# Cross-attention and 4-bit feed-forward on one core: a normed sum that passes through DRAM in two halves

## Chip, core and metric

One core of one Trainium2 chip. The metric is the device time of one execution in microseconds (us). The kernel before takes 1448.23 us, the median of three runs (1447.91 to 1451.94).

## What is computed

For each of 32 batches (128 channels by 1024 positions, all in float32), with `x` the stream and `ctx` the context:

```python
qh = softmax(Wq @ layernorm(x), over the 64 dims of a head) * SCALE   # 8 heads
kh = softmax(Wk @ ctx, over the 1024 positions);  vh = Wv @ ctx
context = kh @ vh^T per head                                          # 64 x 64
out = Wo @ (context^T @ qh) + bo
x1 = x + out / max(||out||_channels, 1e-12) * g * sqrt(128)
w = dequantize_4bit(weight_q4, weight_scale)                          # 1024 x 1024
y = x1 + layernorm(x1) @ w^T + bias
```

## The kernel before, in words

One batch is one tile of 128 partitions (channels) by 1024 positions. Every float32 product is made of three products of a high and a low part (`three_passes`, L239 to L242: hi x hi, lo x hi, hi x lo). So each operand is split: ScalarE (ACT) writes the rounded high part (`hi_...`), and VectorE (DVE) or GpSimd (POOL) subtracts it for the low part (`lo_...`).

The kernel is a software pipeline, written out by hand: `pipeline` (L217) calls `iteration(t)` of each engine for t = -1 to 2, then a loop over t = 3 to 29 (27 passes of the same text), then t = 30 to 34. The `else` branch of each `iteration` is the pass of the loop. A call such as `blocks_x(-2)` does that step for batch t - 2. Each engine takes its steps in the order in which they are written; between engines there are only semaphores. All DMAs are issued by the SP queue, in its own written order. TensorE (PE) writes to eight PSUM banks: `ql` for query logits, `kl` for key logits, `tb` for transposes, `yb` for the feed-forward, `ob` for the products of attention.

The steps near the change, for one batch:

- `leave_out` (ACT, L703 and L709) writes the squares `sq` and the scaled output `o1` out of `ob`; PE sums the squares (L485); `row` (ACT, L716) copies the sums to `ss_r`. SP carries them through DRAM to another layout (`ss_store`, `ss_load`), DVE takes the maximum with a floor (`ss_floor`, L946), POOL raises to -1/2 (`one_over`, L1164), and SP brings that back, broadcast to all partitions, in the tile `nrm` (`rn_store`, `rn_load`).
- `o_times` (DVE, L952) and `add_x1` (POOL, L1170) make x1 in `xr`; `stats2`, `mean2` and `deviate2` its mean and deviation.
- `norm_x1` (ACT, L744) writes the normed sum into `nrm`.
- The feed-forward needs it transposed. `blocks_x` (DVE, L957) transposes each 32 x 32 block in place; `xs_store` (SP, L357) writes the blocks to DRAM (`xs_d`, "x1_blocks") in four DMAs of 32 partitions each, in pieces of 128 bytes; `xs_load` (SP, L364) waits for all four and reads them back in another order in four DMAs, in pieces of 512 bytes.
- `hi_x` (ACT, L757), in two parts of 512 columns, waits for all four loads and writes `xT_hi`; `lo_x` (POOL, L1182) writes `xT_lo`; `ffn` (PE) uses both, and `finish` (DVE, L972) adds to `x1b`, in which `add_bias` (POOL, L1176) has put x1 plus bias.

Other steps that the rows below show: `ld_ct` (SP, L265) loads the transposed context to `cx`, 512 KB in 1024 pieces; `hi_ct` (ACT, L680) and `lo_ct` (POOL, L1118) split it. `hi_q` and `lo_q` (L644, L867) split a transposed block of queries, `hi_k` and `lo_k` (L666, L879) one of keys; a transpose on PE (L411) waits until `lo_q` or `lo_k` has freed one of its two banks. `scale_q` is POOL's L1107, `k_max` DVE's L873.

Each engine's order in a pass, around the change (batch offsets as in the text of the kernel):

```python
# SP
rn_store(-2); rn_load(-2); xs_store(-2); xs_load(-2); ld_ct(1); ld_xa(1); ss_store(-1)
store(-3); ld_bias(-2); ss_load(-1); ld_c(2); ld_xr(-1)
# ACT, start of a pass
exp_q(2, 0); copy_m(1, 0); hi_q(0, 0); leave_out(1, -1); hi_x(0, -2); row(-1); exp_q(3, 0)
exp_q(4, 0); hi_x(1, -2); hi_a(0); hi_ct(1); hi_q(1, 0); exp_k(0, 1); hi_q(2, 0)
# POOL, start of a pass
lo_xn(1, 0); scale_q(0, 0); scale_q(1, 0); lo_x(0, -2); scale_q(2, 0); lo_x(1, -2)
lo_ct(1); scale_q(3, 0); lo_a(0); add_bias(-2); one_over(-1); deviate1(1); scale_q(4, 0)
```

Of the kernel before, what the change touches and what calls it, by code (L numbers as in the profile page):

```python
# [10 lines left out]
ACT = mybir.ActivationFunctionType  # L11
# [56 lines left out]
def build(nc, x, ctx_in, ctx_t, wq_t, wk_t, wv, wo_t, bo, g, q4_t, scale_t, f_bias, out):  # L68
# [9 lines left out]
    with ExitStack() as stack:  # L78
# [6 lines left out]
        def sem(name):  # L85
            return stack.enter_context(nc.semaphore(name))
# [65 lines left out]
        ss_out, ss_in, rn_out, rn_loaded = sem("ss_out"), sem("ss_in"), sem("rn_out"), sem("rn_loaded")  # L152
        xs_out, xs_in = sem("xs_out"), sem("xs_in")
        raw_loaded, small_loaded = [sem(f"raw_loaded{k}") for k in range(4)], sem("small_loaded")
# [92 lines left out]
        def _(sp):  # L247

            def iteration(t):
# [24 lines left out]
                def ld_xr(d):  # L274
                    if live(t, d):
                        if isinstance(t, int) and t + d == 0:
                            sp.wait_ge(w_bits, 2 * PAIRS)
                        wait(sp, x1b_done, 1, t, d - 1, 1)
                        wait(sp, xn1_done, 1, t, d - 1, 1)
                        sp.dma_start(xr[:], x_d[rows(d), :]).then_inc(res_loaded, 16)  # L280
# [70 lines left out]

                def xs_store(d):

                    if live(t, d) and not last(t, d):
                        sp.wait_ge(x_blocks, nth(1, t, d, 1))
                        for a in range(4):
                            sp.dma_start(xs_d.rearrange("i (m a j) -> a i m j", a=4, j=32)[a],  # L357
                                         nrm[32 * a:32 * a + 32, :].rearrange("i (m j) -> i m j", j=32)).then_inc(xs_out, 16)

                def xs_load(d):  # L360
                    if live(t, d) and not last(t, d):
                        sp.wait_ge(xs_out, nth(64, t, d, 64))
                        for b in range(4):
                            sp.dma_start(nrm[32 * b:32 * b + 32, :].rearrange("i (k c) -> i k c", k=NC),  # L364
                                         xs_d.rearrange("i (k b c) -> b i k c", k=NC, b=4)[b]).then_inc(xs_in, 16)

                if isinstance(t, int) and t == -1:
                    pass
                elif isinstance(t, int) and t == 0:
                    ld_pair(0); ld_step(); ld_c0(); ld_wk(); ld_x0(); ld_wo(); ld_ct(0); ld_pair(1)  # L370
                    ld_small(); ld_wq(); ld_wv(); ld_pair(2); ld_pair(3); ld_c(1); ld_pair(4); ld_pair(5)
                    ld_xa(1); ld_ct(1); ld_pair(6); ld_pair(7); ld_c(2); ld_xa(2); ld_ct(2); ld_xr(0); ld_c(3)
                    ss_store(0); ss_load(0); rn_store(0); rn_load(0); ld_ct(3); ld_xa(3); xs_store(0)
                    xs_load(0); ss_store(1); ss_load(1); ld_bias(0)
                elif isinstance(t, int) and t == 1:
                    ld_c(3)
                elif isinstance(t, int) and t == 2:
                    ld_xr(-1)
                elif isinstance(t, int) and t == B - 1:
                    rn_store(-2)  # L380
                elif isinstance(t, int) and t == B:
                    rn_load(-3); store(-4); ld_bias(-3); xs_store(-3); ld_xr(-2); xs_load(-3); ss_store(-2)
                    ss_load(-2); rn_store(-2); rn_load(-2); xs_store(-2); xs_store(-1); xs_load(-2); store(-3)
                    rn_store(-1); ss_load(-1); ld_bias(-2); ld_xr(-1); rn_load(-1); store(-2)
                elif isinstance(t, int) and t == B + 1:
                    ld_bias(-2)
                elif isinstance(t, int) and t == B + 2:
                    ss_store(-3); xs_load(-3); store(-3)
                else:
                    rn_store(-2); rn_load(-2); xs_store(-2); xs_load(-2); ld_ct(1); ld_xa(1); ss_store(-1)  # L390
                    store(-3); ld_bias(-2); ss_load(-1); ld_c(2); ld_xr(-1)
# [5 lines left out]
        def _(pe):  # L397
            def iteration(t):
# [25 lines left out]
                def turn_x_last(half, d):  # L424
                    if last(t, d):
                        pe.wait_ge(xn1_done, nth(1, t, d, 1 + half))
                        turn(bank_for("xl", half, d), nrm, range(4 * half, 4 * half + 4)).then_inc(turned["xl"], 1)
# [206 lines left out]
        def _(act):  # L634
            nc.scalar.preload_act_table_set("natural_log_exp_and_others")

            def iteration(t):
# [96 lines left out]
                def norm_x1(d):  # L734
                    if live(t, d):
                        act.wait_ge(sh2_done, nth(1, t, d, 1))
                        to = nrm[:].rearrange("p (k e r) -> p k e r", k=4, e=2)
                        of = xr[:].rearrange("p (k r e) -> p k e r", k=4, e=2)
                        if last(t, d):
                            wait(act, xT_lo_done, 2, t, d - 1, 2)  # L740
                            nc.scalar.activation(to[:, 0:2], of[:, 0:2], ACT.Identity, bias=sh2, scale=rs2).then_inc(xn1_done, 1)
                            nc.scalar.activation(to[:, 2:4], of[:, 2:4], ACT.Identity, bias=sh2, scale=rs2).then_inc(xn1_done, 1)
# [86 lines left out]
        def _(dve):  # L829
# [8 lines left out]
            def iteration(t):  # L838
# [114 lines left out]

                def blocks_x(d):
                    if live(t, d) and not last(t, d):
                        dve.wait_ge(xn1_done, nth(1, t, d, 1))
                        nc.vector.transpose(nrm[:], nrm[:]).then_inc(x_blocks, 1)  # L957

# [55 lines left out]
                elif isinstance(t, int) and t == 0:  # L1014
# [25 lines left out]
                    lo_k(2, 1, 2); mean2(0); q_max_of(1, 2); q_total(7, 1); q_recip(6, 1); q_recip(7, 1)  # L1040
                    q_less(1, 2); lo_q(5, 1); blocks_x(0); lo_k(3, 0, 2); lo_k(3, 1, 2); q_max_of(2, 2)
                    q_less(2, 2); q_total(0, 2); q_recip(0, 2); q_max_of(3, 2); lo_q(6, 1); lo_q(7, 1)
# [15 lines left out]
                elif isinstance(t, int) and t == B + 1:  # L1058
                    lo_q(5, -3); q_max_of(0, -2); k_recip(-2); q_total(7, -3); q_less(0, -2); lo_k(3, 0, -2)
                    q_max_of(1, -2); q_recip(7, -3); lo_k(3, 1, -2); blocks_x(-4); q_max_of(2, -2)  # L1060
                    q_less(1, -2); q_less(2, -2); q_total(0, -2); q_total(1, -2); lo_q(6, -3); q_recip(0, -2)
# [5 lines left out]
                    scale_a(-2); finish(0, -4); q_total(7, -2); stats2(-3); mean2(-3); lo_q(3, -2)  # L1067
                    lo_q(4, -2); q_recip(7, -2); blocks_x(-3); stats2(-2); lo_q(5, -2); lo_q(6, -2)
# [184 lines left out]
```

## Time and profile before

| | |
|---|---|
| median of 3 runs | 1448.23 us (1447.91 to 1451.94) |
| the profiled execution | 1445.88 us |
| its span | 1444.2 us |
| mean granted TensorE clock | 0.998 |
| busy: PE, DVE, POOL, ACT | 1408.2, 1271.9, 925.8, 924.4 us |
| DMA | 153.44 MB, mean 106 GB/s |

Times in the rows are from the start of the span. A row of the timeline gives start, duration, engine, line, operation, output<-input and, in brackets, the idle time of that engine before it and what ended it. Instructions of one engine overlap by a little in the record, and PE's matmuls overlap by design (one starts about every 0.23 us for 512 columns), so PE's busy share isn't its share of peak. SPq rows are the issue of a DMA on SP's queue, not its transfer; page part 6 gives the time from issue to landing.

### The profile page before, as it was taken

How to read it: one execution, taken by the hardware profiler on the slowest of the kernel's cores; microseconds unless marked ns; L12 is line 12 of the kernel's file. 1: busy time of each engine (PE TensorE's matmuls, PEld its weight loads, DVE VectorE, ACT ScalarE, POOL GpSimd, SP SyncE). 2: the span in 40 equal slices, each digit the busy share in tenths (PEclk: the TensorE clock that was granted, in tenths of full speed). 3: DMA queues.
4: the chain of work that ended last, by engine and by line, in shares of the span. 5: the costliest groups of instructions: out<-in, count | busy, mean ns of one | idle time of the engine just before them, and what ended most of it. 6: DMA issues, size and time to landing. Idle time of an engine off the chain costs nothing.

```text
span 1444.2 us, 27227 instructions
## 1 busy us (share of the span) xinstructions
PE 1408.2 (98%) x8358; PEld 1161.9 (80%) x8358; DVE 1271.9 (88%) x2130; ACT 924.4 (64%) x1597; POOL 925.8 (64%) x852
## 2 busy tenths in 40 slices
PE   8989999999999999999999999999999999999988
PEld 6767788888888887888888888888888888888866
DVE  7998889998989898989999989899989999988962
ACT  6766666666676666676666676766666766666632
POOL 4766657666656766666766666766666766665742
PEclk9999999999999999999999999999999999999999
DMA  4214333344332344332344333344333334433322
GB/s 135 74 60 117 100 88 91 117 131 128 105 96 79 116 131 129 103 102 76 113 131 131 103 102 85 108 127 131 114 100 83 106 122 131 117 110 83 110 71 94
DMA packets 235666, 153.44 MB, mean 106 GB/s; under 512 B 144092, under 2 KB 209752, under 8 KB 235640
## 3 DMA queue, kind: packets, MB, share of 16 engines
q1 hardware_dynamic: 235640, 153.12, 36.3%
q8 instruction: 14, 0.23, 0.1%
q14 instruction: 12, 0.10, 0.0%
HBM read 119.80 MB, written 33.28 MB: 106 GB/s over the span
## 4 chain that ended last, share of the span: by engine, by line
PE 63%; DVE 20%; issue 10%; DMA 3%; ACT 3%; SPq 1%; POOL 0%; DVEq 0%; ACTq 0%; POOLq 0%
PE tb L411 10%; PE ob L240 7%; PE ob L242 7%; PE ob L241 7%; PE yb L240 4%; PE yb L241 4%; PE yb L242 4%; PE ql L240 3%; DVE qT_lo L867 3%; PE kl L240 3%; DVE qs L849 3%; PE ql L241 3%; PE ql L242 3%; PE kl L242 2%; PE kl L241 2%
## 5 line engine op out<-in xcount | busy, mean ns | idle before, releaser
L1107 POOL TENSOR_TENSOR qs<-qs,q_rz 128x512 f32<-128x512 f32 x256 | 266.7, 1047 | 320.8 <-DVE q_rz L861 320.5
L666 ACT CAST kT_hi<-tb 128x512 fp32r<-128x512 f32 x256 | 147.4, 590 | 168.6 <-PE tb L411 166.5
L240 PE MATMUL yb<-wT_hi,xT_hi 128*128 128x512 f32 x504 | 215.0, 427 | 2.1 <-DVE x1b L972 1.4
L856 DVE TENSOR_REDUCE q_rz<-qs 128x8 f32<-128x512 f32 x256 | 170.4, 676 | 46.3 <-ACT qs L650 46.3
L879 DVE TENSOR_TENSOR kT_lo<-tb,kT_hi 128x512 fp32r<-128x512 f32 x256 | 172.4, 684 | 40.5 <-ACT kT_hi L666 37.8
L242 PE MATMUL yb<-wT_hi,xT_lo 128*128 128x512 f32 x504 | 199.1, 395 | 0.0
L241 PE MATMUL yb<-wT_lo,xT_hi 128*128 128x512 f32 x504 | 198.9, 395 | 0.0
L867 DVE TENSOR_TENSOR qT_lo<-tb,qT_hi 128x512 fp32r<-128x512 f32 x256 | 172.6, 675 | 17.8 <-ACT qT_hi L644 17.8
L650 ACT ACTIVATE qs<-qs 128x512 f32<-128x512 f32 x256 | 159.9, 636 | 33.4 <-DVE qs L849 33.4
L849 DVE TENSOR_TENSOR qs<-ql,q_max 128x512 f32<-128x512 f32 x256 | 173.8, 680 | 4.4
L644 ACT CAST qT_hi<-tb 128x512 fp32r<-128x512 f32 x256 | 150.0, 587 | 41.5 <-PE tb L411 41.4
L843 DVE TENSOR_REDUCE q_max<-ql 128x8 f32<-128x512 f32 x256 | 170.9, 668 | 5.8 <-PE ql L242 5.6
L873 DVE TENSOR_REDUCE k_nmax<-kl 128x1 f32<-128x1024 f32 x128 | 153.3, 1197 | 6.8 <-PE kl L242 4.4
L411 PEld LDWEIGHTS tb<-ident,qs 128*128 128x128 f32 x1024 | 125.6, 141 | 41.8 <-issue 11.1
L411 PE MATMUL tb<-ident,qs 128*128 128x128 f32 x1024 | 153.9, 273 | 4.8 <-DVE qT_lo L867 4.5
L411 PE MATMUL tb<-ident,ek 128*128 128x128 f32 x1024 | 144.6, 273 | 8.2 <-DVE qT_lo L867 5.8
L658 ACT ACTIVATE ek<-kl,k_nmax 128x1024 f32<-128x1024 f32 x128 | 143.9, 1124 | 10.5 <-DVE k_nmax L873 9.2
L240 PE MATMUL ob<-kT_hi,cT_hi 128*128 128x256 f32 x512 | 148.4, 290 | 1.7 <-DVE kT_lo L879 1.5
L411 PEld LDWEIGHTS tb<-ident,ek 128*128 128x128 f32 x1024 | 118.7, 140 | 34.9 <-issue 19.6
L242 PE MATMUL ob<-kT_hi,cT_lo 128*128 128x256 f32 x512 | 144.6, 282 | 0.0
L241 PE MATMUL ob<-kT_lo,cT_hi 128*128 128x256 f32 x512 | 144.5, 282 | 0.0
L703 ACT ACTIVATE sq<-ob,bo_c 128x512 f32<-128x512 f32 x64 | 44.1, 688 | 116.2 <-PE ob L242 116.2
(128 smaller groups left out, 3565.0 us busy)
## 6 DMA issues: line engine op xcount, KB each, us to landing
cx<-in_ctx_dram SPq DMA_DIRECT2D x32, 512.0 KB, 4.2
xa<-in_x_dram SPq DMA_DIRECT2D x32, 512.0 KB, 4.7
cx<-in_ctx_t_dram SPq DMA_DIRECT2D x32, 512.0 KB, 4.1
xr<-in_x_dram SPq DMA_DIRECT2D x32, 512.0 KB, 3.3
x1b<-in_f_bias_dram SPq DMA_DIRECT2D x32, 512.0 KB, 3.7
nrm<-rn_rows SPq DMA_DIRECT2D x31, 512.0 KB, 3.5
x_blocks<-nrm SPq DMA_DIRECT2D x124, 128.0 KB, 3.3
nrm<-x_blocks SPq DMA_DIRECT2D x124, 128.0 KB, 3.0
```

Of the source, the lines that this page charges most:

```text
L240: pe.matmul(dst, w_hi, m_hi, start=start, stop=False)
L241: pe.matmul(dst, w_hi, m_lo, start=False, stop=False)
L242: return pe.matmul(dst, w_lo, m_hi, start=False, stop=stop)
L411: mm = pe.transpose(bank[:, k * P:(k + 1) * P], src[:, at * P:(at + 1) * P], ident[:])
L650: nc.scalar.activation(qs[:, i % 4, :], qs[:, i % 4, :], ACT.Exp).then_inc(q_exp, 1)
L843: nc.vector.tensor_reduce(q_max[:, i % 2, :], heads(ql[i % 2][:]), AX_X, ALU.max).then_inc(q_max_done, 1)
L849: nc.vector.tensor_tensor(heads(qs[:, i % 4, :]), heads(ql[i % 2][:]), q_max[:, i % 2, :].unsqueeze(2).to_broadcast([P, HEADS, DH]), ALU.s ...
L856: nc.vector.tensor_reduce(q_rz[:, i % 4, :], heads(qs[:, i % 4, :]), AX_X, ALU.add).then_inc(q_sum_done, 1)
L867: nc.vector.tensor_tensor(qT_lo[at], bank_of(t, "qT", i, d)[:].rearrange("p (j n) -> p j n", j=JC), qT_hi[at], ALU.subtract).then_inc(take ...
L873: nc.vector.tensor_reduce(k_nmax[:, j:j + 1], kl[:], AX_X, ALU.max, negate=True).then_inc(k_max_done, 1)
L879: nc.vector.tensor_tensor(kT_lo[at], bank_of(t, "kT", 2 * j + half, d)[:].rearrange("p (c k) -> p c k", c=4), kT_hi[at], ALU.subtract).the ...
L1107: nc.gpsimd.tensor_tensor(v, v, q_rz[:, i % 4, :].unsqueeze(2).to_broadcast([P, HEADS, DH]), ALU.mult).then_inc(q_scaled, 1)
```

## The change

The normed sum is handled in two halves of 512 columns all the way: two activations instead of one, two block transposes, four stores and four loads for each half (8 and 8 for a batch, where there were 4 and 4), with a semaphore for the stores and one for the loads of each half. `hi_x` waits for its own half. In SP's order both halves of the stores come first, then both halves of the loads, in the place of the old ones.

```diff
-        xs_out, xs_in = sem("xs_out"), sem("xs_in")
+        xs_out, xs_in = [sem(f"xs_out{k}") for k in range(2)], [sem(f"xs_in{k}") for k in range(2)]
...
-                        wait(sp, xn1_done, 1, t, d - 1, 1)
+                        wait(sp, xn1_done, 2, t, d - 1, 2)
...
-                def xs_store(d):
-
-                    if live(t, d) and not last(t, d):
-                        sp.wait_ge(x_blocks, nth(1, t, d, 1))
+                def xs_store(half, d):
+
+                    if live(t, d) and not last(t, d):
+                        sp.wait_ge(x_blocks, nth(2, t, d, half + 1))
                         for a in range(4):
-                            sp.dma_start(xs_d.rearrange("i (m a j) -> a i m j", a=4, j=32)[a],
-                                         nrm[32 * a:32 * a + 32, :].rearrange("i (m j) -> i m j", j=32)).then_inc(xs_out, 16)
-
-                def xs_load(d):
-                    if live(t, d) and not last(t, d):
-                        sp.wait_ge(xs_out, nth(64, t, d, 64))
+                            sp.dma_start(xs_d[:, half * 4 * HALF:(half + 1) * 4 * HALF]
+                                         .rearrange("i (m a j) -> a i m j", a=4, j=32)[a],
+                                         nrm[32 * a:32 * a + 32, halves(half)]
+                                         .rearrange("i (m j) -> i m j", j=32)).then_inc(xs_out[half], 16)
+
+                def xs_load(half, d):
+                    if live(t, d) and not last(t, d):
+                        sp.wait_ge(xs_out[half], nth(64, t, d, 64))
                         for b in range(4):
-                            sp.dma_start(nrm[32 * b:32 * b + 32, :].rearrange("i (k c) -> i k c", k=NC),
-                                         xs_d.rearrange("i (k b c) -> b i k c", k=NC, b=4)[b]).then_inc(xs_in, 16)
+                            sp.dma_start(nrm[32 * b:32 * b + 32, halves(half)].rearrange("i (k c) -> i k c", k=JC),
+                                         xs_d[:, half * 4 * HALF:(half + 1) * 4 * HALF]
+                                         .rearrange("i (k b c) -> b i k c", k=JC, b=4)[b]).then_inc(xs_in[half], 16)
...
-                    rn_store(-2); rn_load(-2); xs_store(-2); xs_load(-2); ld_ct(1); ld_xa(1); ss_store(-1)
+                    rn_store(-2); rn_load(-2); xs_store(0, -2); xs_store(1, -2); xs_load(0, -2); xs_load(1, -2); ld_ct(1); ld_xa(1); ss_store(-1)
...
-                        else:
-                            nc.scalar.activation(to, of, ACT.Identity, bias=sh2, scale=rs2).then_inc(xn1_done, 1)
+                        for h in (slice(0, 2), slice(2, 4)):
+                            nc.scalar.activation(to[:, h], of[:, h], ACT.Identity, bias=sh2, scale=rs2).then_inc(xn1_done, 1)
...
-                            act.wait_ge(xs_in, nth(64, t, d, 64))
+                            act.wait_ge(xs_in[half], nth(64, t, d, 64))
...
-                def blocks_x(d):
-                    if live(t, d) and not last(t, d):
-                        dve.wait_ge(xn1_done, nth(1, t, d, 1))
-                        nc.vector.transpose(nrm[:], nrm[:]).then_inc(x_blocks, 1)
+                def blocks_x(half, d):
+                    if live(t, d) and not last(t, d):
+                        dve.wait_ge(xn1_done, nth(2, t, d, half + 1))
+                        nc.vector.transpose(nrm[:, halves(half)], nrm[:, halves(half)]).then_inc(x_blocks, 1)
```

The last batch goes another way (its transposes are made on PE) and had its two activations already. The calls outside the loop are changed in the same manner.

## Rows read from the trace of the kernel before

**Rows 1.** Page part 1: busy time, share of the span and instructions of each engine

```profile
PE 1408.2 (98%) x8358; PEld 1161.9 (80%) x8358; DVE 1271.9 (88%) x2130; ACT 924.4 (64%) x1597; POOL 925.8 (64%) x852
```

**Rows 2.** Waits: who waited for whom, total us, times, longest us

```profile
PE tb L411 <- DVE qT_lo L867: 10.3, 29, 2.6
...
PE kl L240 <- ACT ss_r L716: 4.3, 6, 1.6
```

**Rows 3.** Chain of waits, 731 to 748 us: start us, us, what

```profile
734.74 0.06 DVE k_nmax L873
...
741.47 1.10 DVE ss L946
...
746.87 0.63 PE tb L411 x4
```

**Rows 4.** Timeline of DVE, 707 to 752 us

```profile
719.62 0.69 DVE L879 TENSOR_TENSOR kT_lo<-tb,kT_hi 128x512 fp32r<-128x512 f32 x1 [0.16 <-ACT kT_hi L666]
720.23 1.24 DVE L957 STREAM_TRANSPOSE nrm<-nrm 128x1024 f32<-128x1024 f32 x1
...
736.54 0.68 DVE L867 TENSOR_TENSOR qT_lo<-tb,qT_hi 128x512 fp32r<-128x512 f32 x1
...
741.39 1.75 DVE L946 TENSOR_TENSOR ss<-ss,floor_c 128x8 f32<-128x8 f32 x1
```

**Rows 5.** Timeline of POOL, 707 to 752 us

```profile
732.61 1.29 POOL L1182 TENSOR_TENSOR xT_lo<-nrm,xT_hi 128x512 fp32r<-128x512 f32 x1 [0.29 <-ACT xT_hi L757]
...
736.11 2.40 POOL L1118 TENSOR_TENSOR cT_lo<-cx,cT_hi 128x1024 fp32r<-128x1024 f32 x1
...
740.72 2.38 POOL L1176 TENSOR_TENSOR x1b<-xr,x1b 128x1024 f32<-128x1024 f32 x1
```

**Rows 6.** Timeline of ACT, 707 to 752 us

```profile
717.75 1.35 ACT L744 ACTIVATE nrm<-xr,ln 128x1024 f32<-128x1024 f32 x1
...
731.00 0.77 ACT L709 ACTIVATE o<-ob,bg_c,g_c 128x512 f32<-128x512 f32 x1
731.91 0.62 ACT L757 CAST xT_hi<-nrm 128x512 fp32r<-128x512 f32 x1
...
733.75 0.61 ACT L757 CAST xT_hi<-nrm 128x512 fp32r<-128x512 f32 x1
...
734.78 1.05 ACT L680 CAST cT_hi<-cx 128x1024 fp32r<-128x1024 f32 x1
735.73 0.58 ACT L644 CAST qT_hi<-tb 128x512 fp32r<-128x512 f32 x1
```

**Rows 7.** Timeline of SP's queue, 660 to 752 us: issues of DMAs

```profile
721.49 3.03 SPq L357 DMA_DIRECT2D x_blocks<-nrm  x4
727.05 2.53 SPq L364 DMA_DIRECT2D nrm<-x_blocks  x4
729.88 0.40 SPq L265 DMA_DIRECT2D cx<-in_ctx_t_dram  x1
```

**Rows 8.** Issue times by tile (nrm, cx, ss): ns min/median/max, first and last start

```profile
L357 SPq DMA_DIRECT2D x_blocks<-nrm x124: 582/683/1485, 115.3 to 1401.1; - x124
L364 SPq DMA_DIRECT2D nrm<-x_blocks x124: 572/608/1473, 120.9 to 1407.0; - x124
...
L265 SPq DMA_DIRECT2D cx<-in_ctx_t_dram x26: 393/395/397, 212.0 to 1288.7; - x26
...
L339 SPq DMA_DIRECT2D ss<-ss_rows x31: 328/414/432, 89.8 to 1379.5; - x31
```

**Rows 9.** Page part 6: DMA issues, KB each, median us from issue to landing

```profile
cx<-in_ctx_t_dram SPq DMA_DIRECT2D x32, 512.0 KB, 4.1
...
x_blocks<-nrm SPq DMA_DIRECT2D x124, 128.0 KB, 3.3
nrm<-x_blocks SPq DMA_DIRECT2D x124, 128.0 KB, 3.0
```

**Rows 10.** Tile nrm: half of the activation, as the last batch has it

```profile
L741 ACT ACTIVATE nrm<-xr,ln x1: 842/842/842, 1426.5 to 1426.5; 128x512 f32<-128x512 f32 x1
```

More of the change, by code:

```diff
@@ L372, in iteration @@
                     ld_xa(1); ld_ct(1); ld_pair(6); ld_pair(7); ld_c(2); ld_xa(2); ld_ct(2); ld_xr(0); ld_c(3)
-                    ss_store(0); ss_load(0); rn_store(0); rn_load(0); ld_ct(3); ld_xa(3); xs_store(0)
-                    xs_load(0); ss_store(1); ss_load(1); ld_bias(0)
+                    ss_store(0); ss_load(0); rn_store(0); rn_load(0); ld_ct(3); ld_xa(3); xs_store(0, 0); xs_store(1, 0)
+                    xs_load(0, 0); xs_load(1, 0); ss_store(1); ss_load(1); ld_bias(0)
                 elif isinstance(t, int) and t == 1:
@@ L381, in iteration @@
                 elif isinstance(t, int) and t == B:
-                    rn_load(-3); store(-4); ld_bias(-3); xs_store(-3); ld_xr(-2); xs_load(-3); ss_store(-2)
-                    ss_load(-2); rn_store(-2); rn_load(-2); xs_store(-2); xs_store(-1); xs_load(-2); store(-3)
+                    rn_load(-3); store(-4); ld_bias(-3); xs_store(0, -3); xs_store(1, -3); ld_xr(-2); xs_load(0, -3); xs_load(1, -3); ss_store(-2)
+                    ss_load(-2); rn_store(-2); rn_load(-2); xs_store(0, -2); xs_store(1, -2); xs_store(0, -1); xs_store(1, -1); xs_load(0, -2); xs_load(1, -2); store(-3)
                     rn_store(-1); ss_load(-1); ld_bias(-2); ld_xr(-1); rn_load(-1); store(-2)
@@ L387, in iteration @@
                 elif isinstance(t, int) and t == B + 2:
-                    ss_store(-3); xs_load(-3); store(-3)
+                    ss_store(-3); xs_load(0, -3); xs_load(1, -3); store(-3)
                 else:
-                    rn_store(-2); rn_load(-2); xs_store(-2); xs_load(-2); ld_ct(1); ld_xa(1); ss_store(-1)
+                    rn_store(-2); rn_load(-2); xs_store(0, -2); xs_store(1, -2); xs_load(0, -2); xs_load(1, -2); ld_ct(1); ld_xa(1); ss_store(-1)
                     store(-3); ld_bias(-2); ss_load(-1); ld_c(2); ld_xr(-1)
@@ L425, in turn_x_last @@
                     if last(t, d):
-                        pe.wait_ge(xn1_done, nth(1, t, d, 1 + half))
+                        pe.wait_ge(xn1_done, nth(2, t, d, 1 + half))
                         turn(bank_for("xl", half, d), nrm, range(4 * half, 4 * half + 4)).then_inc(turned["xl"], 1)
@@ L740, in norm_x1 @@
                             wait(act, xT_lo_done, 2, t, d - 1, 2)
-                            nc.scalar.activation(to[:, 0:2], of[:, 0:2], ACT.Identity, bias=sh2, scale=rs2).then_inc(xn1_done, 1)
-                            nc.scalar.activation(to[:, 2:4], of[:, 2:4], ACT.Identity, bias=sh2, scale=rs2).then_inc(xn1_done, 1)
-                        else:
-                            nc.scalar.activation(to, of, ACT.Identity, bias=sh2, scale=rs2).then_inc(xn1_done, 1)
+                        for h in (slice(0, 2), slice(2, 4)):
+                            nc.scalar.activation(to[:, h], of[:, h], ACT.Identity, bias=sh2, scale=rs2).then_inc(xn1_done, 1)
                 def hi_x(half, d):
@@ L1040, in iteration @@
                     lo_k(2, 1, 2); mean2(0); q_max_of(1, 2); q_total(7, 1); q_recip(6, 1); q_recip(7, 1)
-                    q_less(1, 2); lo_q(5, 1); blocks_x(0); lo_k(3, 0, 2); lo_k(3, 1, 2); q_max_of(2, 2)
+                    q_less(1, 2); lo_q(5, 1); blocks_x(0, 0); blocks_x(1, 0); lo_k(3, 0, 2); lo_k(3, 1, 2); q_max_of(2, 2)
                     q_less(2, 2); q_total(0, 2); q_recip(0, 2); q_max_of(3, 2); lo_q(6, 1); lo_q(7, 1)
@@ L1059, in iteration @@
                     lo_q(5, -3); q_max_of(0, -2); k_recip(-2); q_total(7, -3); q_less(0, -2); lo_k(3, 0, -2)
-                    q_max_of(1, -2); q_recip(7, -3); lo_k(3, 1, -2); blocks_x(-4); q_max_of(2, -2)
+                    q_max_of(1, -2); q_recip(7, -3); lo_k(3, 1, -2); blocks_x(0, -4); blocks_x(1, -4); q_max_of(2, -2)
                     q_less(1, -2); q_less(2, -2); q_total(0, -2); q_total(1, -2); lo_q(6, -3); q_recip(0, -2)
@@ L1067, in iteration @@
                     scale_a(-2); finish(0, -4); q_total(7, -2); stats2(-3); mean2(-3); lo_q(3, -2)
-                    lo_q(4, -2); q_recip(7, -2); blocks_x(-3); stats2(-2); lo_q(5, -2); lo_q(6, -2)
+                    lo_q(4, -2); q_recip(7, -2); blocks_x(0, -3); blocks_x(1, -3); stats2(-2); lo_q(5, -2); lo_q(6, -2)
                     lo_q(7, -2); finish(1, -4); floor_last(0, -2); floor_last(1, -2); finish(0, -3)
@@ L1071, in iteration @@
                     stats_last(0, -2); stats_last(1, -2); mean2(-2); ss_floor(-2); finish(1, -3)
-                    lo_x_last(0, -2); lo_x_last(1, -2); finish(0, -2); finish(1, -2); blocks_x(-2)
+                    lo_x_last(0, -2); lo_x_last(1, -2); finish(0, -2); finish(1, -2); blocks_x(0, -2); blocks_x(1, -2)
                 elif isinstance(t, int) and t == B + 2:
@@ L1076, in iteration @@
                     mean2(-2); q_total(7, -1); q_recip(7, -1); lo_q(5, -1); q_max_of(0, 0); q_less(0, 0)
-                    lo_k(3, 0, 0); lo_k(3, 1, 0); blocks_x(-2); q_max_of(1, 0); q_less(1, 0); lo_q(6, -1)
+                    lo_k(3, 0, 0); lo_k(3, 1, 0); blocks_x(0, -2); blocks_x(1, -2); q_max_of(1, 0); q_less(1, 0); lo_q(6, -1)
                     q_max_of(2, 0); q_total(0, 0); q_less(2, 0); q_recip(0, 0); lo_q(7, -1); q_max_of(3, 0)
```

## The prediction

> **What bounds the kernel now.** I read the page first. PE is busy 98% of the span [rows 1], so a time below the 1444.2 us span can come only out of PE's own waits. These are few: 10.3 us in 29 waits of the transposes L411 for DVE's qT_lo, and 4.3 us in 6 waits of the key logits for ACT's copy ss_r [rows 2]. The first is small but comes once in every pass of the loop, and it marks where PE has no reserve left. So I followed the chain of waits through one pass of 43.0 us (707 to 750) [rows 3]. It is PE up to 734.7. There it leaves PE for DVE's k_nmax, stays on DVE for 12 us, through ss L946, and comes back to PE at 746.87 with the transposes that wait for qT_lo. So PE and DVE both set the pass: whatever delays DVE or its feeders between 734.7 and 746.7 is paid in full, and only about 0.4 us a pass (the wait itself) can be won there.
>
> What feeds that stretch? DVE starts lo_q(1) at 736.54 and ss_floor at 741.39; the latter handles 8 columns, yet takes 1.75 us, to 743.14 [rows 4]. POOL's add_bias runs from 740.72 to 743.10 [rows 5]: ss_floor ends when it ends. The same coincidence stands in every pass that I opened. So POOL's order is part of the bound: lo_x(0) at 732.61 (0.29 us idle before it, for ACT's xT_hi), then without a gap lo_x(1), lo_ct at 736.11, scale_q, lo_a, add_bias [rows 5]. The page "SBUF — State Buffer" of the Trainium skill says, in its account of the shared port pair, that a VectorE instruction with two SBUF inputs and a GpSimd instruction that reads SBUF exclude each other for a whole instruction; this trace agrees (743.14 against 743.10).
>
> ACT heads both feeders: leave_out's second part from 731.00 to 731.77, hi_x(0) at 731.91, hi_x(1) at 733.75, hi_ct at 734.78 to 735.83, hi_q(1) at 735.73 to 736.31 [rows 6]. ACT's hi_ct releases POOL's lo_ct, 0.28 us before POOL is ready for it; hi_q(1) releases DVE's lo_q(1), 0.23 us before its start. Last SP's queue [rows 7]: four stores 721.49 to 724.52, a wait for their landing, four loads 727.05 to 729.58, then at 729.88 the load of the transposed context, ld_ct, which hi_ct reads.
>
> **The change part by part.** *Norm in halves (L744).* One activation of 1.355 us [rows 6] becomes two of about 0.85 us, as on the last batch [rows 10]. ACT instructions of this trace overlap by about 0.1 us, so ACT is 0.2 us later at hi_k(3,1). DVE waits 0.16 us for that one already (lo_k at 719.62) [rows 4], so blocks_x moves from 720.23 to 720.44. Not less than 0, not more than 0.35.
>
> *Transpose in halves (L957).* One of 1.24 us becomes two; nearest rows are DVE's 128x512 instructions at 0.69 us [rows 4]. SP can start after the first, at 720.44 + 0.68 + 0.02 = 721.14, 0.35 us earlier than 721.49. DVE's extra 0.1 us lies before its idle time in front of k_nmax: nothing.
>
> *Stores and loads in halves (L357, L364).* This is the term that decides. 8 issues become 16 on SP's queue. An issue of the full size takes 683 ns (least 582) for a store and 608 ns (least 572) for a load [rows 8], with 0.045 us between two (four loads in 2.53 us [rows 7]). What does one of half the size take? Size doesn't show in the rows: the store has four times the load's pieces (128 bytes against 512) and takes only 75 ns more; ld_ct with 1024 pieces and 512 KB takes 395 ns, and ss_load with 4 KB takes 414 ns [rows 8]. The low end is half, 0.34 and 0.30 us; the high end is no saving, 0.68 and 0.61. I take values near the high end, 0.62 and 0.59, since the nearest rows in form (32 partitions to DRAM) say that halving pieces saves a few hundredths. Then 8 stores x 0.665 + 8 loads x 0.635 = 10.4 us. Start 721.14, end 731.50; with the 0.30 us of before between, ld_ct is issued at 731.80, against 729.88: 1.92 us later. The old wait between stores and loads (2.5 us) has gone, filled by the second half's stores: first half landed at 723.1 + 3.3 = 726.4 [rows 9], SP free at 726.5.
>
> *What the late ld_ct does.* It lands 4.1 us after its issue [rows 9]: before at 733.98, 0.80 us ahead of hi_ct at 734.78; after at 735.90. hi_ct starts 1.12 us later. POOL's lo_ct moves by 1.12 - 0.28 = 0.84, DVE's lo_q(1) by 1.12 - 0.23 = 0.89. Both go on without a gap to 746.7, where PE waits already. So each pass costs 0.89 us. The loop makes 27 passes; the first and the last batches stand outside it and I count them as one pass more: 28 x 0.89 = 24.9 us. If an issue of half the size takes the full time, ld_ct is 2.6 us later and it is 1.5 us a pass. The point at which nothing is lost is a mean issue of 0.55 us, 1.0 us of delay.
>
> *Waits in halves (hi_x).* hi_x(0) now needs the first four loads only: last one issued at 728.5, landed at 731.5 [rows 9], before ACT is free (731.77). So the row copy ss_r behind it on ACT is no longer held up, and PE's 4.3 us for it [rows 2] go. hi_x(1) needs the last load: issued 730.9, landed 733.9, against 733.75: 0.15 us, hidden by the later ct. The two waits on SP (x_blocks, xs_out) keep ld_ct, ld_xa, ss_store behind them; ld_xr's wait on xn1_done is only renumbered: nothing.
>
> *Bytes* are the same. The page "DMA: Bandwidth & Descriptors" of the Trainium skill (rules for kernel authors) says to coalesce small transfers, and calls those under 64 KB mostly overhead; these go from 128 to 64 KB. [...]
>
> Sum: 24.9 - 4.3 = +20.6 us. On the profiled execution's 1445.88 us that is 1466.5; it stands 2.35 us below the median of the runs, 1448.23, on which it gives 1468.8. I give 1468.
>
> **The rivals.** (A) *Half-size issues are really cheaper*, 0.50 us or less on average, as the 128-partition rows of 0.40 to 0.41 us would allow [rows 8]. Then 16 x 0.545 = 8.7 us, ld_ct goes out at 730.1, within its reserve, and hi_x(0) is early: POOL's 0.29 us before lo_x(0) go each pass (27 x 0.29 = 7.8) and the 4.3 us on ss_r: 1448.2 - 12 = 1436 at best. For it: load and store differ with pieces a little. Against: 4 KB takes as long as 512 KB. 12%.
> (B) *Both balance*: mean issue 0.50 to 0.56 us, or ld_ct lands in less than its median 4.1 us. The loss is 0 to 0.3 us a pass, the gain about 4 us: 1444 to 1452. Also here: the late ct is real but the early lo_x(0) pays for it. 20%.
> (C) *No saving at all in an issue*, the fourth store backed up as now (four take 3.03 us, not 2.6 [rows 7]): 1.5 us x 28 - 4.3 = +38 us, 1486. Here hi_x(1) is late too. 18%.
> (D) My forecast, between (B) and (C), 0.4 to 1.3 us a pass, 1455 to 1480: 50%. That the change doesn't do what it says (halves not overlapping because the second waits for the first's landing) isn't possible by SP's order: the stores of both halves come before the first load.
>
> **How the numbers follow.** Below 1443.9 (faster by over 0.3%, about what a measurement of this kernel can tell from no change): (A) and a part of (B), 0.14. Within: most of (B), 0.18. Slower: (C), (D), 0.68. For 8 in 10 I leave out the best of (A) and the worst of (C): 1441 to 1487. The likeliest case's own range is 1455 to 1480.
>
> **What would show it.** In the profile after: the rows of L357 and L364 with x248 each and their medians; ld_ct's issue time after the first store (8.4 us before, 10.7 forecast); ACT waiting at L680 for DMA cx, which is absent now; PE's waits at L411 for qT_lo up from 10.3 to some 30 us; PE's wait on ss_r gone; a pass of 43.8 to 43.9 us instead of 43.0. If medians of an issue lie under 0.5 us, the step on size is wrong and rival (A) holds; if ld_ct is late and ACT doesn't wait, the landing time was wrong; if ACT waits and the pass stays 43.0, the claim that the DVE stretch sets PE is wrong.

## The result: 1.1% faster, and the profile after

The changed kernel takes 1433.44 us (median of four runs, 1431.76 to 1434.75) against 1448.07 us for the kernel before; the ratio is 0.9893, with a 95% interval of 0.9873 to 0.9913. The forecast was 1468 us with a range of 1441 to 1487: the sign was wrong and the range missed it. The profiled execution of the changed kernel took 1431.76 us, its span is 1430.0 us, 14.2 us less than before.

The page after the change: busy time (part 1, answers to rows 1), the chain of waits (part 4) and the DMAs of the normed sum (part 6, rows 9).

```profile
span 1430.0 us, 27564 instructions
PE 1404.2 (98%) x8358; PEld 1162.1 (81%) x8358; DVE 1267.8 (89%) x2161; ACT 934.1 (65%) x1628; POOL 925.5 (65%) x852
...
PE 90%; DVE 5%; issue 1%; ACT 1%; DMA 1%; POOL 0%; SPq 0%; DVEq 0%; POOLq 0%; ACTq 0%
...
x_blocks<-nrm SPq DMA_DIRECT2D x248, 64.0 KB, 2.0
nrm<-x_blocks SPq DMA_DIRECT2D x248, 64.0 KB, 2.0
```

The kernel before had 63% of its chain on PE, 20% on DVE and 10% in "issue"; now 90% is PE. The detour over DVE in each pass [rows 3] is gone from the chain.

The waits of PE after the change (rows 2: for whom, total us, times, longest):

```profile
PE tb L414 <- DVE qT_lo L868: 4.7, 4, 2.6
...
PE kl L240 <- ACT ss_r L719: 0.8, 1, 0.8
```

Before, it was 10.3 us in 29 waits and 4.3 us in 6 [rows 2]. The four that are left are outside the loop.

These totals don't hold the whole gain, because PE's matmuls overlap and a short wait hides in the overlap. The distance from one start to the next shows it. At the transposes that waited for qT_lo, before (two rows) and after (two rows):

```profile
746.27 0.40 PE L242 MATMUL kl<-c_hi,wkT_lo 128*128 128x512 f32 x1
746.87 0.63 PE L411 MATMUL tb<-ident,ek 128*128 128x128 f32 x4 [0.20 <-DVE qT_lo L867]
...
739.88 0.40 PE L242 MATMUL kl<-c_hi,wkT_lo 128*128 128x512 f32 x1
740.25 0.63 PE L414 MATMUL tb<-ident,ek 128*128 128x128 f32 x4
```

The median step over 20 passes is 0.615 us before and 0.370 us after, where two matmuls in a row without a wait are 0.23 us apart. So the change takes 0.25 us a pass off this wait and leaves 0.14 us of it, although the waits view shows none in the loop. At the key logits that wait for ss_r, PE lost 0.17 us a pass more before than after.

SP's queue after the change (rows 7), issues of one pass and the start of the next, and two more first stores of the longer record, 20 passes apart:

```profile
373.86 4.14 SPq L357 DMA_DIRECT2D x_blocks<-nrm  x8
...
714.84 4.16 SPq L357 DMA_DIRECT2D x_blocks<-nrm  x8
719.12 3.75 SPq L366 DMA_DIRECT2D nrm<-x_blocks  x8
723.16 0.41 SPq L265 DMA_DIRECT2D cx<-in_ctx_t_dram  x1
...
726.97 0.37 SPq L296 DMA_DIRECT2D out_dram<-x1b  x1
729.84 0.36 SPq L287 DMA_DIRECT2D x1b<-in_f_bias_dram  x1
...
1226.38 4.14 SPq L357 DMA_DIRECT2D x_blocks<-nrm  x8
```

From 373.86 to 1226.38 there are 20 passes of 42.63 us. The same 20 before:

```profile
376.12 2.06 SPq L357 DMA_DIRECT2D x_blocks<-nrm  x3
...
1237.46 2.98 SPq L357 DMA_DIRECT2D x_blocks<-nrm  x4
```

43.07 us each. The difference, 0.44 us, is nearly all in the two places just named (0.25 and 0.17 us). Times 28 passes it is 12.3 of the 14.2 us. Eight stores take 4.16 us (forecast 5.3), eight loads 3.75 us (forecast 5.1), so ld_ct goes out 8.32 us after the first store, where it was 8.39 us before [rows 7] and 10.7 us in the forecast.

The issue times of the two lines (rows 8: ns min/median/max):

```profile
L357 SPq DMA_DIRECT2D x_blocks<-nrm x248: 318/501/1627, 116.5 to 1389.6; - x124
L366 SPq DMA_DIRECT2D nrm<-x_blocks x248: 303/430/1656, 120.7 to 1393.5; - x124
```

An issue of half the size takes 0.50 and 0.43 us; the full size took 0.68 and 0.61.

ACT and POOL after the change, at the places of rows 6 and rows 5:

```profile
724.63 0.77 ACT L712 ACTIVATE o<-ob,bg_c,g_c 128x512 f32<-128x512 f32 x1
725.29 0.61 ACT L758 CAST xT_hi<-nrm 128x512 fp32r<-128x512 f32 x1
725.80 0.38 ACT L719 COPY ss_r<-kl 128x256 f32<-128x256 f32 x1
```

```profile
725.98 1.29 POOL L1183 TENSOR_TENSOR xT_lo<-nrm,xT_hi 128x512 fp32r<-128x512 f32 x1
```

hi_x(0) follows leave_out with no idle time (before: 0.14 us between 731.77 and 731.91 [rows 6], and 11.9 us in 24 waits over the run), and POOL has no gap ahead of lo_x(0), where it had 0.29 us [rows 5].

### The profile page after: what moved, and what is told of

It reads as the page before. It is cut to its first block, busy times and chain, and to the rows that moved or that the text cites. A ratio compares the mean times of both kernels' runs of the same rounds, so it can differ in the third digit from the quotient of the medians.

```text
span 1430.0 us, 27564 instructions
## 1 busy us (share of the span) xinstructions
PE 1404.2 (98%) x8358; PEld 1162.1 (81%) x8358; DVE 1267.8 (89%) x2161; ACT 934.1 (65%) x1628; POOL 925.5 (65%) x852
## 4 chain that ended last, share of the span: by engine, by line
PE 90%; DVE 5%; issue 1%; ACT 1%; DMA 1%; POOL 0%; SPq 0%; DVEq 0%; POOLq 0%; ACTq 0%
PE tb L414 15%; PE ob L240 8%; PE ob L242 8%; PE ob L241 8%; PE yb L240 8%; PE yb L241 8%; PE yb L242 8%; PE ql L240 4%; PE kl L240 4%; PE kl L241 4%; PE kl L242 4%; PE ql L241 4%; PE ql L242 4%; PE kl L482 2%; PE kl L488 1%
## 5 line engine op out<-in xcount | busy, mean ns | idle before, releaser
L1127 POOL TENSOR_TENSOR xn_lo<-xa,xn_hi 128x512 fp32r<-128x512 f32 x64 | 110.7, 1730 | 6.0 <-ACT xa L735 6.0
```

## The experiments

Every ratio is to the kernel before, timed on the same chip; the changed kernel's is 0.9893. The times in us of different experiments compare less well: where the floor, the small DMAs and the moved ld_ct were timed, the kernel before took 1451.57 us, and where the later ones were timed 1450.25 us, against 1448.07 us in the result. The expectations name their ranges in us on a base of about 1448 us.

**Which half of the path makes the gain?** First the loads alone in halves: norm, block transpose and stores as before, and both halves of the loads wait for all four stores.

```diff
-                        for h in (slice(0, 2), slice(2, 4)):
-                            nc.scalar.activation(to[:, h], of[:, h], ACT.Identity, bias=sh2, scale=rs2).then_inc(xn1_done, 1)
+                            nc.scalar.activation(to, of, ACT.Identity, bias=sh2, scale=rs2).then_inc(xn1_done, 2)
...
-                        nc.vector.transpose(nrm[:, halves(half)], nrm[:, halves(half)]).then_inc(x_blocks, 1)
+                        nc.vector.transpose(nrm[:], nrm[:]).then_inc(x_blocks, 2)
...
-                        sp.wait_ge(xs_out[half], nth(64, t, d, 64))
+                        sp.wait_ge(xs_out[0], nth(64, t, d, 64))
```

> Only the loads from DRAM stay in halves (8 loads, two semaphores); norm, block transpose and the four stores are whole, as before. Theory T1 (the gain of 14.6 us comes from the first half of xT arriving at ACT about a microsecond earlier, which frees hi_x(0), the row copy and POOL's lo_x(0)): first four half loads are issued by 728.9 instead of 729.6 in the pass of the trace of before, and land in 2.0 instead of 3.0 us, so hi_x(0) no longer waits; at least 10 us of the 14.6 stay, 1434 to 1438 us, ACT's wait at L757 for the DMA near 0 (11.9 before). Theory T2 (the stores' earlier start and quicker landing make the gain): 1446 to 1449 us. Theory T3 (the later ld_ct, here 1.2 us later than before, costs what the prediction said): over 1445 us, with ACT waiting for cx.

Measured: 1473.18 us, ratio 1.0171 (1.0153 to 1.019). Slower, as T3 has it. Its SP queue in one pass and its waits:

```profile
735.00 3.02 SPq L357 DMA_DIRECT2D x_blocks<-nrm  x4
740.61 3.66 SPq L364 DMA_DIRECT2D nrm<-x_blocks  x8
744.69 0.41 SPq L265 DMA_DIRECT2D cx<-in_ctx_t_dram  x1
...
746.88 0.37 SPq L296 DMA_DIRECT2D out_dram<-x1b  x1
751.14 0.35 SPq L287 DMA_DIRECT2D x1b<-in_f_bias_dram  x1
...
779.20 3.01 SPq L357 DMA_DIRECT2D x_blocks<-nrm  x4
```

```profile
POOL x1b L1177 <- DMA x1b<-in_f_bias_dram: 39.2, 31, 8.8
ACT cT_hi L681 <- DMA cx<-in_ctx_t_dram: 11.9, 26, 1.4
```

ld_ct goes out 9.69 us after the first store, 1.3 us later than before, and this pass takes 44.20 us (the mean of 20 is 43.92). So a queue that is late behind the loads is paid in every pass. ACT waits for cx, as said. But the larger wait, 39.2 us, is one that the forecast didn't have: POOL's add_bias waits for the bias. In this pass ld_bias follows its store by 4.26 us, where the changed kernel has 2.87 (726.97 to 729.84): the store now lands while the 1 MB of ld_ct and ld_xa is still on the way.

Then norm, transpose and stores in halves, and the four whole loads of before, behind waits for both halves of the stores:

```diff
-                            act.wait_ge(xs_in[half], nth(64, t, d, 64))
+                            act.wait_ge(xs_in[0], nth(64, t, d, 64))
...
-                        sp.wait_ge(xs_out[half], nth(64, t, d, 64))
+                        sp.wait_ge(xs_out[0], nth(64, t, d, 64))
+                        sp.wait_ge(xs_out[1], nth(64, t, d, 64))
```

> Norm, block transpose and stores in halves (8 stores, two semaphores); the four loads are whole and wait for all stores; hi_x waits for all loads. The 8 stores take about 4.2 us from 0.35 us before the old start, so the last lands near 727.2 in the old pass, as before. T1 (the early first half of the loads): nothing gained, 1446 to 1450 us. T2 (stores): 1433 to 1440 us.

Measured: 1443.97 us, ratio 0.9977 (0.9964 to 0.999), between the ranges of T1 and T2. A little is gained, a fifth of the change's: ACT's waits for the loads fall from 11.9 to 6.6 us. So neither half does it alone. The stores in halves make room on SP's queue, since the second half's issues fill the wait for the first half's landing (in the changed kernel the loads start at 719.12, with the last store's issue over at 719.00; before, there were 2.5 us between); the loads in halves use that room.

**Are the half semaphores needed?** The changed kernel, where hi_x(0) waits for the second half too:

```diff
-                            act.wait_ge(xs_in[half], nth(64, t, d, 64))
+                            act.wait_ge(xs_in[0], nth(64, t, d, 64))
+                            act.wait_ge(xs_in[1], nth(64, t, d, 64))
```

> The changed kernel, but hi_x of either half waits for the loads of both halves, so the half semaphores on the load side give nothing. In the pass traced after the change the last half load is issued at 722.4 and lands in 2.0 us, at 724.5, and hi_x(0) starts at 725.29. T4 (the whole path is shorter, since half-size DMAs land in 2.0 instead of 3.0 to 3.3 us; the separate semaphore isn't needed for it): same as the changed kernel, 1431 to 1436 us. T1 in its strict form (the first half's own semaphore makes the gain): 4 us or more slower, 1438 to 1446 us.

Measured: 1435.28 us, ratio 0.9916 (0.9902 to 0.993); its interval overlaps the changed kernel's. T4 holds: the path as a whole is shorter. In the changed kernel the last load is issued at 719.12 + 3.75 - 0.43 = 722.44, 7.6 us after the first store, and lands in 2.0 us; at full size it was 727.05 + 2.53 - 0.61 = 728.97, 7.5 us after the first store [rows 7], and 3.0 us [rows 9]. That ACT can start on the first half earlier is worth little, if anything, here.

**Do the half activations and transposes matter?** The changed kernel with both whole, and the stores behind them in halves (the first two edits of the first experiment).

> The changed kernel with norm_x1 and blocks_x whole again (one activation, one transpose); stores and loads stay in halves. The first store then starts about 0.35 us later than in the changed kernel, ACT and DVE save 0.2 and 0.1 us a pass. If the half transposes are part of the gain (0.35 us of 1 us of the path): 1436 to 1442 us. If the path has more than 0.4 us of reserve after the change: 1431 to 1435 us.

Measured: 1436.66 us, ratio 0.9926 (0.991 to 0.9942). By the medians it keeps about two thirds of the gain. But its interval touches the changed kernel's, and its mean pass over 20 is 42.63 us, the same as the changed kernel's. So whether the half activations and transposes add anything isn't shown.

**Is it really the late DVE that PE waits for?** The kernel before, where only ss_floor is made so that it reads one SBUF operand, a tile whose second half holds the floor from the start:

```diff
+        ss_f = sb("ss_f", [P, 2 * NC])
...
-                        sp.dma_start(ss8[:], ss_d.rearrange("(p k) -> p k", p=P)).then_inc(ss_in, 16)
+                        sp.dma_start(ss_f[:, 0:NC], ss_d.rearrange("(p k) -> p k", p=P)).then_inc(ss_in, 16)
...
-                        nc.vector.tensor_tensor(ss8[:], ss8[:], floor_c[:], ALU.max).then_inc(ss_max, 1)
+                        nc.vector.tensor_reduce(ss8[:], ss_f[:].rearrange("p (e k) -> p k e", e=2), AX_X, ALU.max).then_inc(ss_max, 1)
```

> The kernel before, with one step changed: ss_floor takes the maximum by a reduce over one tile that holds the sums and the floor side by side, instead of a tensor_tensor of two SBUF operands. Theory L (ss_floor waits for POOL's add_bias to end, and that is what makes DVE late for PE in every pass): ss_floor takes about 0.2 us instead of 1.75, PE's wait at the transposes for qT_lo (10.3 us) falls below 6, the pass from 43.0 to about 42.65 us, 1436 to 1441 us; the wait on ss_r (4.3 us) stays. Rival: ss_floor's length is covered by other waits, or the reduce waits as well: 1446 to 1450 us.

Measured: 1445.07 us, ratio 0.9951 (0.9935 to 0.9968): 6.5 us faster than the kernel before on the same chip (1451.57), with no change on the path through memory. In us this lies between the two ranges; as a ratio it is at the upper end of theory L's. The first row is the step in the kernel before, the second the same step here:

```profile
L946 DVE TENSOR_TENSOR ss<-ss,floor_c x31: 156/1751/1935, 91.7 to 1381.0; 128x8 f32<-128x8 f32 x31
...
L948 DVE TENSOR_REDUCE ss<-ss_f x31: 153/158/170, 92.5 to 1375.1; 128x8 f32<-128x16 f32 x31
```

```profile
PE tb L412 <- DVE qT_lo L869: 6.7, 6, 2.6
PE kl L241 <- ACT ss_r L717: 4.4, 7, 1.2
```

158 ns instead of 1.75 us. The old form isn't long by itself: it takes 156 ns in the first and the last batch, where no add_bias runs beside it, and in each of the other 29 it ends within 0.03 us of add_bias. PE's 29 waits for qT_lo are 6, 6.7 us, a little above the 6 that theory L named. The step from the key logits to the transposes is 0.23 us in every one of 20 passes, where the median was 0.615: the loop's wait is gone there. The mean pass falls by only 0.2 us, to 42.85, so part of the 0.38 comes back at other steps; that wasn't followed further. The wait on ss_r stays, as it should: it hangs on the loads, not on DVE.

The same edit in the changed kernel:

> The changed kernel with ss_floor as a reduce (which took the kernel before from 1451.6 to 1445.1 us, ratio 0.995). If both remedies remove the same wait of PE (the lateness of DVE at lo_q in the pass) they don't add up: within 0.3% of the changed kernel, 1430 to 1437 us. If each removes one of its own: 1424 to 1428 us.

Measured: 1428.47 us, ratio 0.9854 (0.9836 to 0.9872), the fastest of all. Against the changed kernel's 0.9893 the intervals just miss each other: a further 0.4%, a little less than the 0.5% that the edit gave alone. So the two remedies nearly add up (1.1% and 0.5% against 1.5%), in size the second case of the expectation. Its PE waits for qT_lo are as after the change (4.8 us in 3), but the step at the transposes isn't:

```profile
737.65 0.40 PE L243 MATMUL kl<-c_hi,wkT_lo 128*128 128x512 f32 x1
737.89 0.60 PE L415 MATMUL tb<-ident,ek 128*128 128x128 f32 x4
```

The median is 0.232 us against 0.370 after the change, and the mean pass is 42.48 us against 42.63. The change left 0.14 us a pass of the wait for DVE, because ss_floor still takes 1.5 us in it (median), and the reduce takes that rest; the change alone takes the wait on ss_r.

**And the other way: what does a later hi_x(0) cost?** The kernel before, one swap on ACT:

```diff
-                    exp_q(2, 0); copy_m(1, 0); hi_q(0, 0); leave_out(1, -1); hi_x(0, -2); row(-1); exp_q(3, 0)
+                    exp_q(2, 0); copy_m(1, 0); hi_q(0, 0); leave_out(1, -1); row(-1); hi_x(0, -2); exp_q(3, 0)
```

> The kernel before with one swap in ACT's pass: the row copy ahead of hi_x(0). PE's 4.3 us in 6 waits for ss_r go away except outside the loop (2.4 us lie before 200 us), hi_x(0) and POOL's lo_x(0) come up to 0.3 us later, which costs DVE and PE as much a pass where the DMA doesn't hold hi_x(0) longer. If the first is all: 1444 to 1447 us. If lo_x(0) sets PE, as the floor run says: 1448 to 1456 us.

Measured: 1456.65 us, ratio 1.0045 (1.0032 to 1.0057). Slower, though it takes PE's wait on ss_r away except for one of 0.8 us. POOL and the waits of this run:

```profile
738.53 1.30 POOL L1182 TENSOR_TENSOR xT_lo<-nrm,xT_hi 128x512 fp32r<-128x512 f32 x1 [0.77 <-ACT xT_hi L757]
```

```profile
PE tb L411 <- DVE qT_lo L867: 16.3, 31, 2.6
```

POOL idles 0.77 us ahead of lo_x(0), against 0.29 [rows 5], and PE's waits for qT_lo rise from 10.3 to 16.3 us; the step at the transposes is 0.82 us instead of 0.615. Together with the floor run this shows the chain in both directions: hi_x(0), POOL's lo_x(0) to add_bias, ss_floor, lo_q, PE.

**How much reserve has SP's queue behind the loads?** The changed kernel with 3, then 6 small DMAs (4 KB to scratch in DRAM) between the loads and ld_ct:

```diff
+                    for k in range(3):
+                        sp.dma_start(dm_d[k], floor_c[:]).then_inc(dm, 16)
...
-                    rn_store(-2); rn_load(-2); xs_store(0, -2); xs_store(1, -2); xs_load(0, -2); xs_load(1, -2); ld_ct(1); ld_xa(1); ss_store(-1)
+                    rn_store(-2); rn_load(-2); xs_store(0, -2); xs_store(1, -2); xs_load(0, -2); xs_load(1, -2); dummies(); ld_ct(1); ld_xa(1); ss_store(-1)
```

> The changed kernel with 3 small DMAs (4 KB each, floor_c to scratch in DRAM) put on SP's queue between the last load of the normed sum and ld_ct, in every pass of the loop; some 0.4 us each, so ld_ct and all behind it go out 1.2 us later. The reserve of ld_ct in the traced pass after the change: issued 723.16, 3.9 us to landing, hi_ct starts at 728.15, 1.1 us, and 0.3 us more until POOL's lo_ct. If that reserve is right: within 0.3% of the changed kernel, 1431 to 1440 us. If there is none: 1455 to 1470 us.

Measured: 1471.27 us, ratio 1.0131 (1.0117 to 1.0145). The reserve isn't there. One pass of its queue, its waits, and POOL's add_bias and DVE's ss_floor in this pass:

```profile
732.96 4.16 SPq L359 DMA_DIRECT2D x_blocks<-nrm  x8
737.26 3.73 SPq L368 DMA_DIRECT2D nrm<-x_blocks  x8
741.12 1.30 SPq L378 DMA_DIRECT2D dummies<-floor_c  x3
742.71 0.40 SPq L267 DMA_DIRECT2D cx<-in_ctx_t_dram  x1
...
745.09 0.36 SPq L298 DMA_DIRECT2D out_dram<-x1b  x1
749.21 0.36 SPq L289 DMA_DIRECT2D x1b<-in_f_bias_dram  x1
...
777.15 4.15 SPq L359 DMA_DIRECT2D x_blocks<-nrm  x8
```

```profile
POOL x1b L1188 <- DMA x1b<-in_f_bias_dram: 37.2, 30, 8.0
...
ACT cT_hi L694 <- DMA cx<-in_ctx_t_dram: 7.6, 17, 1.9
```

```profile
753.76 2.41 POOL L1188 TENSOR_TENSOR x1b<-xr,x1b 128x1024 f32<-128x1024 f32 x1 [1.29 <-DMA x1b<-in_f_bias_dram]
...
753.81 2.39 DVE L958 TENSOR_TENSOR ss<-ss,floor_c 128x8 f32<-128x8 f32 x1 [0.62 <-DMA ss<-ss_rows]
```

ld_ct is 1.43 us later after the first store (9.75 against 8.32). This pass takes 44.19 us; the mean of 20 is 43.88, 1.26 us more than after the change. ACT's wait for cx is small, as its reserve of 1.1 us would have it. The bill comes by the bias: the store of the result takes 4.0 us to land instead of 2.7 (medians), ld_bias waits for it, and POOL's add_bias waits for ld_bias in every pass. ss_load stands behind ld_bias on SP, so DVE waits as well (9.5 us in 17 waits), and ss_floor, which now starts with add_bias, lasts as long as it: 2.38 us (median) instead of 1.53 after the change.

> The same with 6 small DMAs, 2.4 us. By the prediction's rule (each microsecond of ld_ct beyond its reserve costs one microsecond a pass): 1.0 us x 28 passes, 1460 to 1470 us, with ACT waiting at L683 for cx. If the stretch of DVE and POOL behind it doesn't set PE: under 1445 us. If ld_bias and ss_load, which are late as well, cost on top, as in the run with the loads alone in halves: over 1470 us.

Measured: 1513.43 us, ratio 1.0432 (1.0409 to 1.0455); over the 1470 that was named for the case in which ld_bias costs on top. ld_ct goes out 11.15 us after the first store; the pass takes 45.76 us, the mean of 20 is 45.37. The store's landing takes 4.7 us, and ACT's wait for cx is now 47.3 us in 28 waits.

**Can the loads alone in halves be saved?** The slow first experiment with one step moved on SP:

```diff
-                    rn_store(-2); rn_load(-2); xs_store(0, -2); xs_store(1, -2); xs_load(0, -2); xs_load(1, -2); ld_ct(1); ld_xa(1); ss_store(-1)
+                    rn_store(-2); rn_load(-2); xs_store(0, -2); xs_store(1, -2); ld_ct(1); xs_load(0, -2); xs_load(1, -2); ld_xa(1); ss_store(-1)
```

> The kernel with only the loads in halves (1473 us), with ld_ct moved ahead of the loads, into SP's wait for the stores to land. If that kernel lost by its late ld_ct (ACT waited 11.9 us for it): ld_ct goes out some 4 us earlier, ACT's wait for cx goes, and the time falls to 1433 to 1445 us. If it lost by the late ld_xa, ss_store, store and ld_bias, which stay as late as they are: 1460 us or more.

Measured: 1435.19 us, ratio 0.9886 (0.9872 to 0.9899): all of the change's gain, from a kernel that has its norm, transposes and stores whole. ld_ct now fills SP's wait for the stores to land. So the first experiment lost by what stands late behind the loads on SP, not by the shape of the loads. With it the store lands in 2.7 us (median) again, so the bias isn't late either. The kernel before with ld_ct moved and its loads whole wasn't run; what the move gives without the loads in halves stays open.

The changed kernel with both that order and the new ss_floor:

> The changed kernel with ld_ct between the stores and the loads and ss_floor as a reduce. PE's waits in the loop are already gone after the change, so only PE's own work is left: the same as the changed kernel within 0.3%, 1429 to 1436 us. If SP's earlier ld_ct or the shorter ss_floor help outside the loop too: 1424 to 1429 us.

Measured: 1430.00 us, ratio 0.9863 (0.9848 to 0.9879), no better than the changed kernel with the new floor (0.9854). Its step at the transposes is 0.23 us and its mean pass 42.47 us (42.48 there), and the waits view shows no wait of PE between 200 and 1300 us. So as far as these two measures go, what is left in the loop is PE's own work.

**How does an issue's time go with size?** The changed kernel with its stores and loads cut in two again, 16 and 16 a batch:

```diff
                         for a in range(4):
+                            for q in (2 * half, 2 * half + 1):
+                                sp.dma_start(xs_d[:, q * N:(q + 1) * N].rearrange("i (m a j) -> a i m j", a=4, j=32)[a],
+                                             nrm[32 * a:32 * a + 32, q * QUART:(q + 1) * QUART]
+                                             .rearrange("i (m j) -> i m j", j=32)).then_inc(xs_out[half], 16)
```

> The changed kernel with each store and load of the normed sum cut in two again (256 columns, 32 KB, 32 a batch where the change has 16). Issue medians were 683 and 608 ns at full size, 501 and 430 ns at half. Theory S (a fixed part of about 0.3 us and a part that goes with size): 410 and 340 ns at a quarter, so 16 stores and 16 loads take 13.4 us and ld_ct goes out 5 us later than in the changed kernel: 1540 us or more. Theory F (half was the floor, the rest was waiting for earlier transfers): 500 and 430 ns again, 16.5 us: 1600 us or more. If ld_ct's lateness were covered: under 1450 us.

Measured: 1651.23 us, ratio 1.1385 (1.1369 to 1.1402).

```profile
L358 SPq DMA_DIRECT2D x_blocks<-nrm x496: 318/451/1412, 116.9 to 1608.6; - x166
L367 SPq DMA_DIRECT2D nrm<-x_blocks x496: 363/427/1226, 124.7 to 1616.2; - x166
```

```profile
812.75 7.72 SPq L358 DMA_DIRECT2D x_blocks<-nrm  x16
820.60 7.42 SPq L367 DMA_DIRECT2D nrm<-x_blocks  x16
828.30 0.41 SPq L265 DMA_DIRECT2D cx<-in_ctx_t_dram  x1
```

Loads go 608, 430, 427 ns with size halved twice, stores 683, 501, 451: nearer to theory F (half is about the floor) than to S. ld_ct is 7.2 us later than in the changed kernel (15.55 against 8.32), and the mean pass of 20 is 49.93 us, 7.3 us more: again about one for one. A pass waits for the transfers themselves here as well: ACT's hi_x waits 129.6 us in 61 waits for the loads, so the slope isn't ld_ct's alone. The mean granted TensorE clock was lower here too, 0.967 against 0.998; what that costs wasn't separated.

## Why the prediction was wrong, point by point

- *What bounds the kernel*: right. PE, and in each pass the stretch of DVE and POOL from k_nmax to lo_q; the floor run and the swap on ACT move the time as that says. That 0.4 us a pass can be won there came out right by luck. The 10.3 us were spread over the passes, but only 4.2 us of them lie in the 20 passes from 373 to 1226 us (0.2 us each), and 5.0 us lie before 200 or after 1330 us. The step from start to start has the 0.38 us (0.615 against 0.23).
- *Norm in halves, transpose in halves*: right and small. The activation's halves take 875 ns, the transpose's 700 ns.
- *Stores and loads in halves*: this is the step that failed: the prediction held that size doesn't show in an issue's time. "I take values near the high end, 0.62 and 0.59" measured 0.50 and 0.43; the 16 issues take 8.0 us in place of 10.4. The argument was that size doesn't show in the rows, since 512 KB on 128 partitions and 4 KB cost alike. But those rows were of DMAs over other numbers of partitions. Among the DMAs of 32 partitions there was one size only, so no row spoke about size for them. The measured issue is 0.7 of the full one, between the ends of half and no saving, and the value taken lay too near the high end.
- *Landing*: also mis-sized, in the same direction. The sum used the full size's 3.3 and 3.0 us for halves; they take 2.0 us. Of the path from the last load's issue to hi_x(0) this is 1.0 us.
- *The late ld_ct*: it didn't arise, because ld_ct isn't late: 8.32 us after the first store, where it was 8.39. That lateness on SP costs about one for one is right; against the changed kernel, 1.43 us cost 1.26 us a pass with 3 small DMAs, and 2.83 us cost 2.74 with 6. The path by which it costs was wrong. I had cx, hi_ct and lo_ct with a reserve of 1.03 us; the chain over the result's store, ld_bias and ss_load to add_bias and ss_floor has nearly none, and I had not followed SP's queue beyond ld_ct. Waits for cx grow large only with 6 small DMAs (47.3 us).
- *Waits in halves*: the 4.3 us on ss_r fell to 0.8, as said; not by the separate semaphore but by the shorter path, since the run in which hi_x waits for both halves has 0.8 as well.
- *Rival (A)*, at 12%, is what happened: an issue below 0.50 us on average, POOL's gap before lo_x(0) and the ss_r wait gone, 1436 at best; it was 1433.4. Its two terms held up: 0.29 us a pass at lo_x(0), of which PE got back 0.25, and 4.3 us on ss_r, where PE got back 0.17 us a pass, 4.8 us over 28. The price of the mechanism that I thought likeliest depended on one number that no row gave, with ends of 0.32 and 0.65 us and the turning point at 0.55. Such a bound, lying on both sides of the turning point, should have put the chances near even.

## What to carry to other kernels

When a change multiplies DMAs on one queue, the time from the first issue to the next step behind them decides. Follow the queue to the end of the pass, since the later steps can have less reserve than the first one. Count it with an issue time measured on the same partition count at the new size, and if no row has that, let the range cover both signs. Fill the queue's wait for a landing with an independent load: with the loads in halves, one moved call gave as much here as halves all the way. An instruction of a few columns that takes 1.75 us is waiting for something: here it was enough to make it read one SBUF operand (moving it away from the other engine's long instruction wasn't run). And where an engine's instructions overlap in the record, look for short waits in the distance from start to start; the waits view can miss them.

## What the hardware showed that I had not expected

- SP's issue of a 32-partition DMA depends on its size (and with it on the number of its pieces; the two weren't separated) down to about a floor: 0.68 and 0.61 us at 128 KB, 0.50 and 0.43 at 64 KB, 0.45 and 0.43 at 32 KB. The first store of a group took 0.32 us at half size and 0.61 us at full size (medians), so the size shows where no issue of the group is ahead as well.
- Issued in groups, they land in 3.3 and 3.0 us at 128 KB, 2.0 us at 64 KB, 1.7 and 1.8 us at 32 KB.
- A 512 KB store that is issued shortly after two 512 KB loads lands in 4.0 us (3 small DMAs ahead of these) or 4.7 us (6), and in 2.7 us where they have had longer to finish: it follows the second load's issue by 1.7, 1.2 and 3.1 us (medians).
- DVE's maximum over 8 columns took 1.75 us as a tensor_tensor of two SBUF operands beside POOL's add and 0.158 us as a reduce of one, in the same place. The page "SBUF — State Buffer" of the Trainium skill has both as rules (who interferes with whom: a tensor_tensor with both inputs in SBUF contends with GpSimd's reads, a reduce doesn't), and these runs agree.
- The page "DMA: Bandwidth & Descriptors" of the Trainium skill advises to coalesce small transfers and calls those under 64 KB mostly overhead (rules for kernel authors). The 32 KB run agrees: it lost 14%. The step from 128 to 64 KB, which stays at that bound, gained 1.1%. The bytes were the same in all three; the issues took 5.6, 7.9 and 15.1 us a batch. At 64 KB they fill SP's wait for the landing, so that ld_ct isn't later, and at 32 KB it is 7.2 us later.
